# Another order of the score matmuls within a slot, and casts moved to other slots

## The chip, the cores and the metric

The kernel runs on one core of one Trainium2 chip. The metric is the device time of one execution in microseconds (us). The kernel before has a median of 1885.77 us over 3 runs (1883.76 to 1886.52).

## The reference

One pre-norm transformer layer on x of shape (2, 2048, 256) in float32, with 16 heads of 16 features. Only the attention part is touched by the change:

```python
x = x + attn(layernorm(x));  x = x + ffn(layernorm(x))
# attn:
scores = einsum('bhqd,bhkd->bhqk', q, k) / sqrt(16)
decay_mask[h,q,k] = sum_n mix[h,n] * decay[h,n] ** |q - k|      # 2 decays per head
probs = softmax(scores * decay_mask, axis=-1)
out = einsum('bhqk,bhkd->bhqd', probs, v) @ Wo.T + bo
# ffn: ternary weights, relu, 1024 hidden features
```

## The kernel before, in words

Three blocks follow one another: `token_block` (layer norm and the q, k, v projections), `attention_block`, and `ffn_block`. The engines' programs in each block are written out by hand, instruction by instruction, and each engine runs its own in order. They are tied by counting semaphores (`wait_ge`, `then_inc`).

`attention_block` runs 16 **steps** (`STEPS`), one for each batch and pair of heads. A step has 32 **slots** (`SLOTS`): 2 heads by 16 blocks of 128 tokens. Two streams of work run side by side in a slot `s`, and a third behind them:

- **The maxima of the block `s + 12`** (`max_scores` on PE, L1070, and `max_block` on DVE, L960 to L964). TensorE (PE) computes one row block of scores against all 2048 keys, as four items `k` = 0 to 3 of 512 columns each. Items 0 to 2 are one matmul of 512 columns, item 3 is three (256, 128, 128). Each item goes into one bank of `ring`, which has only three banks (`RING = 3`), in turn. VectorE (DVE) takes the maximum of each bank with a reduction and then frees it (`ring_free`). Item n may be written only after item n-3 has been read, so item 3 of a slot waits for item 0 of the same slot, item 0 for item 1 of the slot before, and so on.
- **The exponentials of the tiles `2s` and `2s + 1`.** `scores(t)` (PE, L1101, and L1098 for the diagonal part) fills a tile of 128x1024 scores in one of the two `tile` buffers; ScalarE (ACT) takes its exponential into `probs` (L933). Tile t waits for the exponential of tile t-2 (`exp_done`). In half of the slots the tiles hold the diagonal: three fp16 matmuls and a 128-column fp32 transpose (L1098) for each tile. In the other half a tile is two matmuls of 512 columns.
- **The products of the slot before** (`products(s - 1)`, PE, L1117): eight fp32 matmul instructions.

A **unit** is 8 slots. In slot 4 of a unit (`RED_SLOT`) DVE reduces the maxima once more (L973). In slot 5 (`TURN_SLOT`) ACT repeats them (`repeat_max`, L913), PE transposes them into one more ring bank behind the products (`turn_max`, L1084, "the turn" below), and DVE splits them (`split_max`, L982 to L987), before it goes on to the maxima of the next slot. SyncE (SP) then loads them into the q operand.

Beside this the operands of the next pair of heads are built (`PairBuilder`): ten chunks c = 0 to 9. GpSimd (POOL) multiplies a chunk by its decay factors (`multiply`, L176), ACT casts it to fp16 (`cast`, L184), and POOL takes the rest that fp16 lost (`rest`, L190). POOL's order is rest 0, rest 1, product 2, product 3, rest 2, product 4, rest 3, and so on to product 9, rest 8, rest 9, with `diag_minus_max` (L870) between them. ACT makes cast c behind the exponentials of slot `hi_slot[c]`. A cast of c >= 2 waits for the product c, and ACT with it. When all ten rests are done, SP loads the last parts of the new q and k operands; item 3 of the maxima of slot 20 is the first that needs them. In the last step nothing is built, and slots 20 to 31 have no maxima.

Of the kernel before, what the change touches and what calls it, by code (L numbers as in the profile page):

```python
# [603 lines left out]
LEAD = UNIT_SLOTS + 4  # L604
# [17 lines left out]
def ring_item(slot, k):  # L622

    turns = sum(1 for s in range(min(slot, 0), max(slot, 0)) if s % UNIT_SLOTS == TURN_SLOT and s >= 1 - UNIT_SLOTS)
    return ITEMS * slot + k + (turns if slot > 0 else -turns)
# [7 lines left out]
def score_parts(block, side):  # L633


    at = block * P
    parts = []
    for level, hs in enumerate(LEVELS):
        mate = (at // hs) ^ 1
        for col in range(mate * hs, (mate + 1) * hs, min(hs, 512)):  # L640
            parts.append((level, col, min(hs, 512)))
    parts.append((RAW, at, P))
    return [p for p in parts if side is None or p[1] // HALF == side]


def attention_block(nc, a, keep, builder, scr):
# [5 lines left out]
    with ExitStack() as ctx:  # L652
# [72 lines left out]
            order += [("product", c), ("rest", c - 1)]  # L725
        order.append(("rest", CHUNKS - 1))
        pool_steps = (order[:5], order[5:14], order[14:], [])
        hi_slot = (0, 1, 3, 4, 6, 8, 9, 11, 12, 14)

        @block.sync  # L730
        def _(sp):
# [318 lines left out]
        def _(pe):  # L1050
            def max_scores(slot, b, ks, i, o=0):

                h, q = b // BLOCKS % 2, b % BLOCKS
                q0 = q * P % HALF
                parts = score_parts(q, None)
                banks = [[parts[0]], [parts[1]], [parts[2]], parts[3:]]
                for k in ks:
                    n = ring_item(slot, k)
                    if n + AHEAD_ITEMS - RING + 1 > 0:
                        pe.wait_ge(ring_free, RING_STEP * o + n + AHEAD_ITEMS - RING + 1)  # L1060

                    need = {(0, 0): (k_in[h][0], q_in[h][0][0]), (0, 3): (k_in[h][1], q_in[h][0][1]),
                            (UNIT_SLOTS, 0): (q_in[h][1][0],), (UNIT_SLOTS, 3): (q_in[h][1][1],)}.get((q, k), ())
                    for done in need:
                        pe.wait_ge(done, PART_DMAS * QUADS * (i + 1 + b // SLOTS))
                    if (q, k) == (0, 3):
                        pe.wait_ge(raw_in[h], 2 * PART_DMAS * QUADS * (i + 1 + b // SLOTS))
                    col = 0
                    for j, (level, first, width) in enumerate(banks[k]):
                        last = nc.tensor.matmul(ring[:, n % RING, col:col + width],  # L1070
                                                q_stack[h][0:STACK, q // UNIT_SLOTS, level, q0:q0 + P],
                                                k_stack[h][0:STACK, level, first:first + width],
                                                start=(j == 0), stop=True, skip_group_check=True)
                        if k == ITEMS - 1 and j == 0 and slot >= 0 and slot % BLOCKS == BLOCKS - 1:
                            last.then_inc(stack_free[slot // BLOCKS], 1)
                        col += width
                    last.then_inc(ring_full, 1)

            def turn_max(slot, count, more=True, o=0):

                n = turn_item(slot, more)
                pe.wait_ge(ring_free, RING_STEP * o + n + AHEAD_ITEMS - RING + 1)
                pe.wait_ge(repeated_ready, count)
                nc.tensor.transpose(ring[0:MAXROWS * LO_ROWS, n % RING, 0:P],  # L1084
                                    max_repeated[:].rearrange("p r b -> p (r b)"), ident[:]).then_inc(ring_full, 1)

            def scores(t, o):

                u, kb = t // BLOCKS, t % BLOCKS
                h, half = u // 2, u % 2  # L1090
                pe.wait_ge(exp_done, EXPS * o + t + 1)
                started = set()
                for level, first, width in score_parts(kb, half):
                    col = first - half * HALF
                    bank, at = col // 512, col % 512
                    out = tile[t % 2][:, bank, at:at + width]
                    if level == RAW:
                        last = nc.tensor.matmul(out, diag[h][:, kb], ident[:], is_transpose=True,  # L1098
                                                start=bank not in started, stop=True, skip_group_check=True)
                    else:  # L1100
                        last = nc.tensor.matmul(out, k_stack[h][:, level, kb * P:(kb + 1) * P],  # L1101
                                                q_stack[h][:, half, level, col:col + width],
                                                start=bank not in started, stop=True, skip_group_check=True)
                    started.add(bank)
                last.then_inc(tile_full, 1)

            def products(j, o):


                u = j // UNIT_SLOTS  # L1110
                h = u // 2
                for par in range(2):
                    t = 2 * j + par
                    pe.wait_ge(exp_done, EXPS * o + t + 3)
                    for qt in range(2):
                        row = (2 * par + qt) * ROWS
                        last = nc.tensor.matmul(acc[row:row + ROWS], v_ones[h][:, t % BLOCKS],  # L1117
                                                probs[:, t % 4, qt * 512:(qt + 1) * 512],
                                                start=(j % UNIT_SLOTS == 0), stop=(j % UNIT_SLOTS == UNIT_SLOTS - 1),
                                                skip_group_check=True)  # L1120
                        if j % UNIT_SLOTS == UNIT_SLOTS - 1 and (par, qt) == (0, 1):
                            last.then_inc(probs_used, 1)
                last.then_inc(acc_full if j % UNIT_SLOTS == UNIT_SLOTS - 1 else probs_used, 1)

            def total_weights():
                pe.wait_ge(sums_ready, 2)
                nc.tensor.matmul(ring[:, 0, 0:2], ones[:], abs_sum[:], start=True, stop=True).then_inc(total_ready, 1)
# [24 lines left out]
            def step(i, o, more):  # L1152
                for s in range(SLOTS):
                    ahead = more or s + LEAD < SLOTS
                    if ahead:
                        max_scores(s, s + LEAD, (0, 1), i, o)
                    if s % UNIT_SLOTS == 0:
                        u = s // UNIT_SLOTS
                        pe.wait_ge(rows_in, QUADS * (UNITS * i + u + 1))
                        pe.wait_ge(diag_ready, UNITS * i + u + 2)  # L1160
                    scores(2 * s, o)
                    if ahead:
                        max_scores(s, s + LEAD, (2,), i, o)
                    scores(2 * s + 1, o)
                    if s == SLOTS - 1 and o == STEPS - 1:
                        products(s - 1, o)
                    if ahead:
                        max_scores(s, s + LEAD, (3,), i, o)
                    j = s if s == SLOTS - 1 and o == STEPS - 1 else s - 1
                    if j < 0 and o > 0:  # L1170
                        products(SLOTS - 1, o - 1)
                    if j >= 0:
                        if j % UNIT_SLOTS == 0:
                            pe.wait_ge(acc_free, UNITS * i + j // UNIT_SLOTS + 1)
                        if j % (2 * UNIT_SLOTS) == 0:
                            pe.wait_ge(v_in[j // (2 * UNIT_SLOTS)], QUADS * (i + 1))
                        products(j, o)
                    if s % UNIT_SLOTS == TURN_SLOT and (more or s + UNIT_SLOTS < SLOTS):
                        turn_max(s, UNITS * i + s // UNIT_SLOTS + 2, more, o)
                    if not more and s == TOTAL_SLOT:  # L1180
                        total_weights()
                    if not more and s >= W_SLOT and s < W_SLOT + W_TURNS // 2:
                        for q in range(2):
                            turn_w(2 * (s - W_SLOT) + q)

            for_steps(step)


# [416 lines left out]
```

## Time and profile before

| | |
|---|---|
| median of 3 runs | 1885.77 us |
| the profiled execution: its time, its span | 1886.52 us, 1884.7 us |
| busy over the span: PE, DVE, ACT, POOL | 94%, 84%, 70%, 41% |
| mean granted TensorE clock | 0.965 |
| the 16 attention steps | about 185 to 1700 us of the span |

The span runs from the first to the last instruction, and the time of the execution is 1.8 us more. A row of the timeline has the start in us, the busy time in us, engine, line, operation, output and input with their shapes, and the count of instructions merged into it. Matmuls are pipelined: two that follow one another overlap in these rows, so the distance between their starts is what one costs, not its duration.

### The profile page before, as it was taken

The numbers are of one execution on the slowest core, as the hardware profiler recorded it, in microseconds if no ns is written. First come the engines' busy times: TensorE is split into PE (matmuls) and PEld (weight loads), VectorE is DVE, ScalarE is ACT, GpSimd is POOL, SyncE is SP. The second block draws the span as 40 slices with busy tenths as digits, with TensorE's granted clock in tenths as the row PEclk, the third lists the DMA queues.
The fourth block names the chain that finished last, engine by engine and source line by source line (L and its number), as shares of the span: only waits on it lengthen the run. The fifth ranks groups of instructions, "written<-read, shape, count | busy, mean of one in ns | idle before, by whom it ended". The sixth has DMA issues, their size and how long they took to land. (4 is left out here: it accounts for less than half of the span.)

```text
span 1884.7 us, 32075 instructions
## 1 busy us (share of the span) xinstructions
PE 1772.6 (94%) x11794; PEld 787.5 (42%) x11794; DVE 1584.5 (84%) x3768; ACT 1327.7 (70%) x1518; POOL 781.1 (41%) x403
## 2 busy tenths in 40 slices
PE   6747999999999999999999999999999999985998
PEld 4422444444444444444444444444444444423666
DVE  5667898989898989898989898989898989955785
ACT  2343868686868686868686868686868686672555
POOL 3040909090909090909090909090909090011010
PEclk9875999999999999999999999999999999997999
DMA  6988263636364636363636363636363734307531
GB/s 125 281 266 195 68 157 94 157 93 157 94 157 95 157 95 156 94 157 94 157 93 157 94 156 95 157 95 157 94 157 93 158 93 112 108 21 192 143 93 34
DMA packets 132441, 242.61 MB, mean 129 GB/s; under 512 B 27696, under 2 KB 62896, under 8 KB 122032
## 3 DMA queue, kind: packets, MB, share of 16 engines
q1 hardware_dynamic: 129376, 237.84, 51.7%
q0 software_dynamic: 560, 2.36, 1.3%
q8 instruction: 92, 1.51, 0.3%
q10 hardware_dynamic: 2352, 0.40, 0.1%
q14 instruction: 61, 0.50, 0.1%
HBM read 69.08 MB, written 44.56 MB: 60 GB/s over the span
## 5 line engine op out<-in xcount | busy, mean ns | idle before, releaser
L933 ACT ACTIVATE probs<-tile 128x1024 f32<-128x1024 f32 x1024 | 1000.3, 1023 | 309.5 <-PE tile L1098 164.4
L960 DVE TENSOR_REDUCE part_max<-ring 128x1 f32<-128x512 f32 x1536 | 964.1, 682 | 131.1 <-PE ring L1070 131.1
L1070 PE MATMUL ring<-k_stack,q_stack 96*128 96x512 f16 (+2 forms) x3072 | 715.1, 314 | 25.7 <-DMA q_stack<-lo 16.5
L1101 PE MATMUL tile<-q_stack,k_stack 98*128 98x512 f16 (+2 forms) x2560 | 585.3, 326 | 0.5 <-ACT probs L933 0.2
L1117 PE MATMUL acc<-probs,v_ones 128*32 128x512 f32 x4096 | 546.1, 605 | 0.0
L1070 PEld LDWEIGHTS ring<-k_stack,q_stack 96*128 96x128 f16 x3072 | 265.9, 99 | 531.7 <-DVE part_max L960 386.2
L870 POOL TENSOR_TENSOR diag<-diag,row_max 128x1024 f32<-128x1024 f32 x64 | 121.5, 1899 | 615.9 <-DVE row_max L973 615.9
L1101 PEld LDWEIGHTS tile<-q_stack,k_stack 98*128 98x128 f16 x2560 | 249.5, 98 | 277.4 <-ACT probs L933 8.1
L176 POOL TENSOR_TENSOR decayed<-qk,table_in 128x1024 f32<-128x1024 f32 x128 | 305.5, 2394 | 91.0 <-DMA table_in<-table_scratch 77.5
L962 DVE TENSOR_REDUCE part_max<-ring 128x1 f32<-128x384 f32 x512 | 279.1, 545 | 8.5 <-PE ring L1070 8.5
L190 POOL TENSOR_TENSOR lo<-decayed,hi 128x1024 f16<-128x1024 f32 x120 | 255.5, 2134 | 0.0
L184 ACT CAST hi<-decayed 128x1024 f16<-128x1024 f32 x128 | 133.9, 1046 | 38.1 <-POOL decayed L176 37.7
L964 DVE CUSTOM_DVE_ANT_0 diag<-ring,mask 128x128 f32<-128x128 f32 x512 | 143.4, 280 | 2.0
L1098 PE MATMUL tile<-ident,diag 128*128 128x128 f32 x512 | 142.7, 279 | 0.0
L190 POOL TENSOR_TENSOR lo<-qk,hi 128x1024 f16<-128x1024 f32 x30 | 64.1, 2137 | 186.0 <-ACT hi L184 186.0
L1117 PEld LDWEIGHTS acc<-probs,v_ones 128*32 128x32 f32 x4096 | 80.8, 108 | 56.9 <-issue 3.0
L1374 ACT ACTIVATE h_hi<-up,b_col 128x512 f16<-128x512 f32 x64 | 43.9, 686 | 54.0 <-PE up L1516 53.4
L1444 DVE TENSOR_TENSOR h_lo<-hidden,h_hi 128x512 f16<-128x512 f32 x64 | 50.1, 783 | 31.9 <-ACT hidden L1375 31.3
L1098 PEld LDWEIGHTS tile<-ident,diag 128*128 128x128 f32 x512 | 71.1, 139 | 6.9
L1335 POOL TENSOR_TENSOR x_bias<-x_res,bo_all 128x1024 f32<-128x1024 f32 x8 | 18.8, 2347 | 120.4 <-DVE y L1413 103.2
L1494 PE MATMUL attn<-wot,heads 128*128 128x256 f32 x128 | 32.1, 408 | 19.3 <-DVE heads L1406 19.3
L1375 ACT ACTIVATE hidden<-up,b_col 128x512 f32<-128x512 f32 x64 | 43.7, 682 | 0.0
(142 smaller groups left out, 974.4 us busy)
## 6 DMA issues: line engine op xcount, KB each, us to landing
q_stack<-hi SPq DMA_DIRECT2D x320, 128.0 KB, 3.8
k_stack<-hi SPq DMA_DIRECT2D x128, 256.0 KB, 4.3
q_stack<-lo SPq DMA_DIRECT2D x160, 128.0 KB, 3.0
table_in<-table_scratch SPq DMA_DIRECT2D x64, 256.0 KB, 8.4
k_stack<-lo SPq DMA_DIRECT2D x64, 256.0 KB, 3.8
out_scratch<-heads_out SPq DMA_DIRECT2D x64, 256.0 KB, 2.9
v_scratch<-v_out SPq DMA_DIRECT2D x8, 1024.0 KB, 6.8
q_scratch<-q_out SPq DMA_DIRECT2D x32, 256.0 KB, 4.0
```

Of the source, the lines that this page charges most:

```text
L176: self.nc.gpsimd.tensor_tensor(self.source(c), self.half_view(self.qk[:], level, side), self.factors(level, side), ALU.mult).then_inc(self ...
L184: self.nc.scalar.copy(self.half_view(self.hi[:, level], level, side), self.source(c)).then_inc(self.hi_ready, 1)
L190: ops.tensor_tensor(self.half_view(self.lo[:, level], level, side), self.source(c), self.half_view(self.hi[:, level], level, side), ALU.su ...
L870: nc.gpsimd.tensor_tensor(part, part, row_max[:, half].unsqueeze(2).broadcast_to([P, UNIT_SLOTS, P]), ALU.subtract).then_inc(diag_ready, 1)
L933: nc.scalar.activation(probs[:, t % 4], tile[t % 2][:].rearrange("p a b -> p (a b)"), ACT.Exp, scale=1.0 / (SCALE * SCALE * HEAD_DIM ** 0. ...
L960: nc.vector.tensor_reduce(out[:, k:k + 1], ring_bank(n), AX.X, ALU.max).then_inc(ring_free, 1)
L962: nc.vector.tensor_reduce(out[:, 3:4], ring_bank(n)[:, 0:3 * P], AX.X, ALU.max).then_inc(blocks_seen, 1)
L964: nc.vector.tensor_tensor_reduce(out=diag[h][:, q], in0=ring_bank(n)[:, 3 * P:4 * P], in1=mask[h][:], scale=1.0, scalar=-3.0e38, op0=ALU.m ...
L1070: last = nc.tensor.matmul(ring[:, n % RING, col:col + width], q_stack[h][0:STACK, q // UNIT_SLOTS, level, q0:q0 + P], k_stack[h][0:STACK, ...
L1098: last = nc.tensor.matmul(out, diag[h][:, kb], ident[:], is_transpose=True, start=bank not in started, stop=True, skip_group_check=True)
L1101: last = nc.tensor.matmul(out, k_stack[h][:, level, kb * P:(kb + 1) * P], q_stack[h][:, half, level, col:col + width], start=bank not in s ...
L1117: last = nc.tensor.matmul(acc[row:row + ROWS], v_ones[h][:, t % BLOCKS], probs[:, t % 4, qt * 512:(qt + 1) * 512], start=(j % UNIT_SLOTS = ...
```

## The change

Two edits. On PE the items of the maxima are issued at other places among the scores of the slot: items 0 and 1 behind the first tile instead of ahead of it, and item 2 behind the second tile, together with item 3. The slot's waits for the max rows and the diagonal stay ahead of the first tile. On ACT four of the ten casts move: c = 5 from slot 8 to 7, c = 7 from 11 to 10, c = 8 from 12 to 13, c = 9 from 14 to 15.

```diff
-        hi_slot = (0, 1, 3, 4, 6, 8, 9, 11, 12, 14)
+        hi_slot = (0, 1, 3, 4, 6, 7, 9, 10, 13, 15)
...
                 for s in range(SLOTS):
                     ahead = more or s + LEAD < SLOTS
-                    if ahead:
-                        max_scores(s, s + LEAD, (0, 1), i, o)
                     if s % UNIT_SLOTS == 0:
                         u = s // UNIT_SLOTS
                         pe.wait_ge(rows_in, QUADS * (UNITS * i + u + 1))
                         pe.wait_ge(diag_ready, UNITS * i + u + 2)
                     scores(2 * s, o)
                     if ahead:
-                        max_scores(s, s + LEAD, (2,), i, o)
+                        max_scores(s, s + LEAD, (0, 1), i, o)
                     scores(2 * s + 1, o)
                     if s == SLOTS - 1 and o == STEPS - 1:
                         products(s - 1, o)
                     if ahead:
-                        max_scores(s, s + LEAD, (3,), i, o)
+                        max_scores(s, s + LEAD, (2, 3), i, o)
```

## Rows read from the trace of the kernel before

**Rows 1.** Busy time by engine in one stretch of 95 us of the attention block.
```profile
core 0: us, PE busy (x) PEld busy (x) DVE busy (x) ACT busy (x) POOL busy (x), PEclk, DMA share, GB/s
655.00:750.00 95.00, 94.75 (x651) 39.22 (x649) 85.44 (x210) 74.30 (x83) 47.34 (x22) 1.00 0.54 125
```

**Rows 2.** Timeline of PE, slot 20 of a step, tiles without the diagonal.
```profile
716.23 0.60 PE L1070 MATMUL ring<-k_stack,q_stack 96*128 96x512 f16 x2
...
717.10 0.38 PE L1070 MATMUL ring<-k_stack,q_stack 96*128 96x512 f16 x1
717.32 0.59 PE L1101 MATMUL tile<-q_stack,k_stack 98*128 98x512 f16 x2
717.75 0.39 PE L1070 MATMUL ring<-k_stack,q_stack 96*128 96x256 f16 x3
718.07 1.07 PE L1117 MATMUL acc<-probs,v_ones 128*32 128x512 f32 x8
719.07 0.39 PE L1070 MATMUL ring<-k_stack,q_stack 96*128 96x512 f16 x1
```

**Rows 3.** Timeline of DVE, the same slot: its first reduction, and its last instruction.
```profile
716.65 0.69 DVE L960 TENSOR_REDUCE part_max<-ring 128x1 f32<-128x512 f32 x1 [0.41 <-PE ring L1070]
...
719.13 0.08 DVE L964 DVE_READ_ACCUMULATOR2_ANT part_max<- 128x1 f32 x1
```

**Rows 4.** Timeline of PE's weight loads, the first two of slot 21.
```profile
719.06 0.11 PEld L1070 LDWEIGHTS ring<-k_stack,q_stack 96*128 96x128 f16 x2 [0.84 <-DVE part_max L960]
```

**Rows 5.** Timeline of PE, slot 19, tiles with the diagonal: second tile and item 3.
```profile
714.41 0.54 PE L1101 MATMUL tile<-q_stack,k_stack 98*128 98x512 f16 x3
...
714.91 0.39 PE L1070 MATMUL ring<-k_stack,q_stack 96*128 96x256 f16 x3
```

**Rows 6.** Timeline of PE, the turn of slot 21 and slot 22 behind it.
```profile
721.91 0.30 PE L1084 MATMUL ring<-ident,max_repeated 128*64 128x128 f32 x1
722.04 0.60 PE L1070 MATMUL ring<-k_stack,q_stack 96*128 96x512 f16 x2
...
723.08 0.39 PE L1070 MATMUL ring<-k_stack,q_stack 96*128 96x512 f16 x1
...
723.74 0.39 PE L1070 MATMUL ring<-k_stack,q_stack 96*128 96x256 f16 x3
```

**Rows 7.** Timeline of DVE around the same turn, slot 21 into slot 22.
```profile
721.97 0.08 DVE L964 DVE_READ_ACCUMULATOR2_ANT part_max<- 128x1 f32 x1
722.24 0.28 DVE L982 TENSOR_SCALAR max_rows<-ring 64x128 f16<-64x128 f32 x1 [0.19 <-PE ring L1084]
...
722.87 0.15 DVE L987 COPY scrap<-ring 8x1 f32<-8x1 f32 x1
722.95 0.67 DVE L960 TENSOR_REDUCE part_max<-ring 128x1 f32<-128x512 f32 x1
```

**Rows 8.** Waits over the whole span: who waited for whom, us, times, longest.
```profile
ACT hi L184 <- POOL decayed L176: 37.7, 52, 2.2
...
PE ring L1084 <- ACT max_repeated L913: 3.3, 14, 0.3
```

**Rows 9.** Timeline of PE, starts of the slots 0 and 12 of one step.
```profile
657.02 0.61 PE L1070 MATMUL ring<-k_stack,q_stack 96*128 96x512 f16 x2
...
691.93 0.61 PE L1070 MATMUL ring<-k_stack,q_stack 96*128 96x512 f16 x2
```

**Rows 10.** Timeline of ACT: two casts, and the exponentials of slot 20.
```profile
660.63 1.05 ACT L184 CAST hi<-qk 128x1024 f16<-128x1024 f32 x1
...
692.05 1.05 ACT L184 CAST hi<-decayed 128x1024 f16<-128x1024 f32 x1
...
717.36 1.94 ACT L933 ACTIVATE probs<-tile 128x1024 f32<-128x1024 f32 x2 [0.97 <-PE tile L1101]
```

**Rows 11.** Timeline of POOL: first rest, product 7, rests 8 and 9.
```profile
661.76 2.14 POOL L190 TENSOR_TENSOR lo<-qk,hi 128x1024 f16<-128x1024 f32 x1 [11.79 <-ACT hi L184]
...
689.02 2.35 POOL L176 TENSOR_TENSOR decayed<-qk,table_in 128x1024 f32<-128x1024 f32 x1
...
702.25 4.22 POOL L190 TENSOR_TENSOR lo<-decayed,hi 128x1024 f16<-128x1024 f32 x2
```

**Rows 12.** DMA issues: the last k load of a step, and issues' median time to landing.
```profile
710.56 0.61 SPq L744 DMA_DIRECT2D k_stack<-hi  x1
```
```profile
k_stack<-hi SPq DMA_DIRECT2D x128, 256.0 KB, 4.3
```

## The prediction

> **What bounds the kernel now.** I read the stretches first. In a stretch of the attention block PE is busy for 94.75 of 95 us at a granted clock of 1.00, DVE for 85, ACT for 74, POOL for 47 [rows 1]. The time is thus PE's, and only two things can change it: PE's work, which this change leaves as it is, and the moments in which PE stands. These hardly show as idle time, since matmuls overlap in the rows, so I went by the distances between starts in the timeline.
>
> In a slot without the diagonal, items 0 and 1 take 0.44 us, a tile takes 0.43 (717.32 to 717.75), item 2 takes 0.22, item 3 0.32 and the products 1.00, so the slot takes 719.07 - 716.23 = 2.84 with nothing between [rows 2]. With the diagonal a tile takes 0.50 [rows 5], and a slot 2.97. PE runs without a gap in such slots; 16 of each kind are 93.0 us, and four turns of 0.14 each (721.91 to 722.04 [rows 6]) make 93.5. The steps come about 94.3 apart: with the two losses below, 0.8 us, the slots' sum is 94.3, and 16 such steps are the 1509 us that the block takes. The 0.8 us that PE loses in a step lies in two places:
>
> - Behind a turn. From the turn to item 3 it is 723.74 - 721.91 = 1.83 us [rows 6]; the work between is 0.14 + 0.44 + 2 x 0.43 + 0.22 = 1.66. The 0.17 are item 2's wait for the turn's bank: DVE ends its copy at 723.02 [rows 7], item 2 starts at 723.08 [rows 6]. With the diagonal the longer tile covers part, and 0.11 is lost. Two of each kind: 0.56 a step.
> - The turn of slot 13 waits for ACT's copy of the maxima, in 14 of the steps, 3.3 / 14 = 0.24 us each [rows 8], because ACT stood behind a cast that waited for POOL.
>
> **The change, item by item.** No instruction is added or removed. What moves is the distance between item 0 and item 3, which share a bank.
>
> Before, items 0 and 3 were a whole slot's work apart, 717.75 - 716.23 = 1.52 us [rows 2]. After, between them stand item 1, one tile and item 2: 0.22 + 0.43 + 0.43 with item 0's own 0.22 counted in, that is five matmuls of 512 columns at 0.215 (0.43 for two [rows 2]) = 1.08 us. With the diagonal it is 3 x 0.215 + 0.50 = 1.15.
>
> What item 3 needs in that time: item 0's matmul to the start of its reduction, 716.65 - 716.23 = 0.42; the reduction, 0.69 [rows 3]; from the end of a read to the matmul that waited for it, 723.08 - 723.02 = 0.06 [rows 6, 7]. The sum is 1.17. Before, 0.35 of cover was left. Now item 3 is late by 1.17 - 1.08 = 0.09 us in a slot without the diagonal, and by 1.17 - 1.15 = 0.02 in one with it. DVE can't do better: it is waiting when item 0 comes (idle 0.41 before it [rows 3]), so 1.17 is all latency. And the wait doesn't pay itself back, since PE has no idle time in which to catch up.
>
> - Plain slots without the diagonal: 14 a step, 14 x 0.09 = **+1.26**. Plain ones with it: 14 x 0.02 = **+0.28**.
> - Slots behind a turn, where DVE is late. DVE ends its slot 2.56 us after its first reduction starts (716.65 to 719.21 [rows 3]); in the new order that start is 0.43 + 0.42 = 0.85 behind the slot's start, so DVE ends at 3.41, and the turn, after a slot of 2.93, finds it busy for 0.48 more (before: 721.97 + 0.08, which is 0.14 [rows 6, 7]). The split takes 722.95 - 722.24 = 0.71 to the next reduction, that takes 0.67 [rows 7], and 0.06 go to item 3: 0.48 + 0.71 + 0.67 + 0.06 = 1.92 behind the turn. Its own work brings item 3 there at 0.14 + 0.43 + 1.08 = 1.65, with the diagonal at 1.79. It is late by 0.27 and 0.13 instead of 0.17 and 0.11: four turns cost 0.80 instead of 0.56, **+0.24**. Item 2 now stands behind the second tile and its wait for the turn's bank is covered.
> - The tiles come earlier. Tile 2s ends 0.44 us sooner in its slot, and so ACT's exponentials start sooner (717.36 [rows 10], 1.13 behind the slot's start; new 0.69). An idle ACT of 0.97 a slot takes that up, and PE gains nothing by it in a plain slot. In slot 13 the cast no longer stands ahead of the copy for the turn: **-0.24**.
> - The casts. POOL is one serial chain from rest 0 to rest 9 (661.76 to 706.47 [rows 11]); it starts 0.44 sooner, as the first cast does. Cast 7 goes a slot ahead, to slot 10, but its product is done at 689.02 + 2.35 - 0.44 = 690.93 [rows 11]. ACT stands waiting for it, casts until 691.98 (1.05 [rows 10]), and then makes the first exponential of slot 11 until about 692.9 (two take 1.94, they overlap by 0.1). The first tile of slot 12 needs that one. It would have started at 691.93 [rows 9] (slot 0 at 657.02) plus 0.8 of delay collected by then (seven plain slots at 0.09, the one behind the turn 0.10, three with the diagonal 0.06) = 692.7, and is let go at about 692.95: **+0.2**. And in the new order this tile stands ahead of items 0 and 1, so nothing covers the wait. Cast 5 in slot 7 waits for product 5 in the same way, about 1.1 us; the exponential of slot 8 then ends as the tile of slot 9 starts: nothing, within 0.1. Casts 8 and 9 go later; their waits for POOL of the 37.7 us [rows 8] go, and rest 9 ends about 1.7 us later than 706.47.
> - That delay goes on to SP: the last k load was issued at 710.56 and takes 4.3 us to land [rows 12], so it lands at 714.9, new 716.6. Item 3 of slot 20 needs it at 717.75 [rows 2], new about 718.9. Covered with 2.3 us. If the cover were gone, each us would cost 15.
> - The max rows and diagonal, needed 0.44 sooner by the first tile of a unit, are issued two slots ahead: the split ends at 723.02 [rows 7], its unit begins at 732. Nothing.
>
> Sum for a full step: 1.26 + 0.28 + 0.24 - 0.24 + 0.2 = 1.74 us. Fifteen such are 26.1. The last step has maxima in slots 0 to 19 only and no casts: 7 x 0.09 + 11 x 0.02 + 0.12 for its two turns = 1.0. Together 27.1 us on the profiled execution's 1886.5, which lies 0.7 above the median shown: 1913.6, or 1912.9 by the median. I say 1913.5.
>
> The Trainium skill speaks harder against this change. "TensorE: Matmul & The Clock Gate" says (in "Architectural detail") that the queue can pull a weight load ahead of matmuls that are running, and (in "LDWEIGHTS") that one of 128 columns takes 128 / 1.2 = 107 ns. A load that waits for a late bank can't be pulled ahead, so by these a late item 3 might pay 0.1 us more, and the sum would be near 1963. The trace shows a load at 719.06 with its matmul at 719.07 [rows 4, 2], so it seems to pay about 0.01; that the page also lets a matmul begin before its weights are all in place agrees with this.
>
> **The rivals.**
>
> A, the ring wait isn't there. If item 0's bank came free 0.09 us sooner than I add up, plain slots would cost nothing. POOL would still hold PE to 692.95 at slot 12, 1.0 us later than before, and the turns add 0.2, slot 13 gives back 0.24: 15 x 0.95 = 14, so 1900. Against it: the three terms of 1.17 are each read from a row.
>
> B, faster. The tiles coming first clears PE's own losses: the wait behind the turns (0.56) and the one in slot 13 (0.24) go, 0.8 a step, 1886.5 - 12 = 1874. For it speaks that both waits lie in the order that is changed. It needs item 3 to be released within 1.08 us of item 0 even behind a turn, and POOL's product to be done by the end of slot 10's exponentials; the rows miss the one by 0.09 to 0.27 and the other by some 0.5.
>
> C, no change to be seen: A's ring without POOL's wait, and the turns as they are. It would take both exceptions at once.
>
> D, a late item 3 pays for its weight load. The load takes 0.11 for two [rows 4], 0.1 for one; 32 late items a step at 0.1 add 3.2 x 15 + 2 = 50: 1963. The row against it is that of the load and matmul starting together.
>
> E, something late grows: the loads of the next pair past slot 20, or ACT's waits at slots 7 and 10 larger than reckoned by 0.5 us each. One us a step more gives 1929.
>
> **How the numbers follow.** The forecast holds 0.66, E 0.12, A 0.08, D 0.04, B 0.06, C 0.04. The ends: each of the three terms in 1.17 is read to 0.01, and 0.03 either way in 28 slots is 0.8 us a step, 13 us in all, so the forecast's own range is 1900 to 1927. Eight in ten takes in A below and E above: 1896 to 1931. Faster by over 0.2% (what a measurement of this kernel can tell from no change) is B, 0.06. Within 0.2% is C, 0.04. Slower: 0.90.
>
> **What would show it.** Slots without the diagonal 2.93 apart instead of 2.84; a wait of PE's load for item 3 on the reduction of item 0 in nearly each slot; ACT's exponential starting 0.7 us behind the slot's start; 1.92 from turn to item 3; no wait of the turn in slot 13; more time of ACT's casts waiting for POOL's product 5 and 7, and a PE wait on the exponential in slot 12; steps 96.1 apart. It would be wrong if plain slots stay at 2.84 (A or B), or grow by 0.2 (D).

## The result and the profile after

The changed kernel takes 1915.74 us (median, 1913.74 to 1916.29 in 4 runs) against 1884.97 us in the runs beside it: 1.0161 times as long, with a 95% interval of 1.0143 to 1.0178. It is 30.8 us slower; 27.1 were forecast. The profiled execution spans 1912.9 us.

PE is still busy for nearly all of a stretch, and its clock is the same as in [rows 1]. PE's busy time hardly differs; what does is that in the same 95 us PE got through 16 matmuls fewer, and the other engines through less as well (columns as there):

```profile
655.00:750.00 95.00, 94.36 (x635) 35.84 (x632) 83.39 (x207) 72.21 (x82) 47.41 (x22) 1.00 0.53 123
```

So again the distances between starts tell, not the busy time. PE's timeline of the changed kernel, slot 20 of a step, which answers to [rows 2]:

```profile
725.04 0.60 PE L1101 MATMUL tile<-q_stack,k_stack 98*128 98x512 f16 x2
725.48 0.60 PE L1070 MATMUL ring<-k_stack,q_stack 96*128 96x512 f16 x2
725.92 0.59 PE L1101 MATMUL tile<-q_stack,k_stack 98*128 98x512 f16 x2
726.35 0.69 PE L1070 MATMUL ring<-k_stack,q_stack 96*128 96x512 f16 x4
726.97 1.06 PE L1117 MATMUL acc<-probs,v_ones 128*32 128x512 f32 x8
727.97 0.39 PE L1101 MATMUL tile<-q_stack,k_stack 98*128 98x512 f16 x1
```

Items 2 and 3 take 0.62 us here (726.35 to 726.97); in [rows 2] they took 0.22 and 0.32. The slot is 2.93 us long instead of 2.84. The reduction of item 0 in the same slot, from VectorE's timeline, and the weight load of item 3, from that of PE's loads:

```profile
725.90 0.69 DVE L960 TENSOR_REDUCE part_max<-ring 128x1 f32<-128x512 f32 x1 [0.37 <-PE ring L1070]
```
```profile
726.64 0.22 PEld L1070 LDWEIGHTS ring<-k_stack,q_stack 96*128 96x128 f16 x3 [0.41 <-DVE part_max L960]
```

This is the wait itself: item 0 starts at 725.48, its reduction at 725.90 and ends at 726.59, and item 3's load goes at 726.64. From item 0 to item 3 are 1.17 us, in the kernel before 1.52 [rows 2]. The load, which in other places runs ahead of its matmul, stood for 0.41 us until VectorE had read the bank. Item 2 streams in most of that time, so PE itself loses 0.09.

All slots were measured in this way. The table has the mean distance from the products of one slot to those of the next, over 15 steps, worked out from the starts in each trace; slots that are not shown are like the plain ones of their kind, but for slot 11 of e3 (2.95). The runs e1 to e8 are told below.

| slot | before | after | e1 | e2 | e3 | e4 | e5 | e6 | e7 | e8 |
|---|---|---|---|---|---|---|---|---|---|---|
| plain, no diagonal | 2.84 | 2.93 | 2.93 | 2.84 | 2.84 | 2.84 | 2.84 | 2.84 | 2.84 | 2.93 |
| plain, diagonal | 2.97 | 3.00 | 3.00 | 2.97 | 2.97 | 2.97 | 2.97 | 2.97 | 2.97 | 3.00 |
| 6 and 22 (behind a turn) | 3.15 | 3.15 | 3.15 | 3.15 | 2.96 | 3.26 | 3.15 | 3.09 | 3.09 | 3.15 |
| 9 | 2.84 | 3.38 | 2.93 | 3.58 | 2.84 | 2.84 | 2.84 | 2.84 | 2.84 | 2.93 |
| 12 | 2.97 | 3.26 | 3.00 | 3.44 | 2.97 | 2.97 | 2.97 | 2.97 | 2.97 | 3.17 |
| 14 (behind slot 13's turn) | 3.46 | 3.16 | 3.15 | 3.21 | 3.44 | 3.29 | 3.21 | 3.39 | 3.10 | 3.15 |
| 16 | 2.97 | 3.00 | 3.08 | 2.97 | 3.17 | 3.45 | 2.97 | 3.07 | 2.97 | 3.00 |
| 30 (behind a turn) | 3.21 | 3.16 | 3.16 | 3.21 | 3.10 | 3.29 | 3.21 | 3.10 | 3.10 | 3.15 |
| a step | 94.33 | 96.33 | 95.71 | 95.28 | 94.08 | 94.94 | 94.07 | 94.14 | 93.74 | 95.80 |

A step is 2.00 us longer. From the first products of the block to the last it is 30.8 us more, 0.85 of them in the last step, and so much is the difference of the medians too. The spans of the two profiles differ by 28.2 only, since the first products of this execution started 2.4 us sooner (188.1 against 190.5). Part of that lay ahead of slot 0. In slots 0 and 1 PE ran at a mean granted clock of 0.77 in this execution (184 to 188 us) where it had 0.50 in the one before; why it rose sooner stays open.

Behind the turn (slot 22), PE and then VectorE, to be read against [rows 6, 7]:

```profile
730.90 0.30 PE L1084 MATMUL ring<-ident,max_repeated 128*64 128x128 f32 x1
731.04 0.60 PE L1101 MATMUL tile<-q_stack,k_stack 98*128 98x512 f16 x2
```
```profile
731.31 0.08 DVE L964 DVE_READ_ACCUMULATOR2_ANT part_max<- 128x1 f32 x1
731.31 0.28 DVE L982 TENSOR_SCALAR max_rows<-ring 64x128 f16<-64x128 f32 x1
...
732.01 0.67 DVE L960 TENSOR_REDUCE part_max<-ring 128x1 f32<-128x512 f32 x1
```

And the waits of the changed kernel (who waited for whom, us, times, longest), of which [rows 8] has those of before:

```profile
ACT hi L184 <- POOL decayed L176: 60.7, 66, 2.2
...
ACT heads_out L924 <- PE acc L1117: 22.4, 48, 1.2
...
PE tile L1101 <- ACT probs L933: 8.8, 30, 0.4
```

The last is new: twice in each of 15 steps PE stands waiting for ScalarE. The middle one is new too, and nobody had forecast it. The wait of the turn for ScalarE's copy is gone from the list.

### The profile page after: what moved, and what is told of

It is laid out like the page before. It is cut to its first block and busy times, and to the rows that moved or that the text cites. A ratio compares the mean times of both kernels' runs of the same rounds, so it can differ in the third digit from the quotient of the medians.

```text
span 1912.9 us, 32075 instructions
## 1 busy us (share of the span) xinstructions
PE 1793.8 (94%) x11794; PEld 747.2 (39%) x11794; DVE 1582.7 (83%) x3768; ACT 1322.7 (69%) x1518; POOL 782.0 (41%) x403
## 5 line engine op out<-in xcount | busy, mean ns | idle before, releaser
L1070 PE MATMUL ring<-k_stack,q_stack 96*128 96x512 f16 (+2 forms) x3072 | 661.1, 314 | 26.0 <-DMA q_stack<-lo 16.5
L1101 PEld LDWEIGHTS tile<-q_stack,k_stack 98*128 98x128 f16 x2560 | 211.7, 98 | 570.5 <-ACT probs L933 342.3
L924 ACT COPY heads_out<-acc 128x512 f32<-128x512 f32 x64 | 37.5, 586 | 22.4 <-PE acc L1117 22.4
```

## The experiments

**e1, the new order alone** (casts in the old slots):

```diff
-        hi_slot = (0, 1, 3, 4, 6, 7, 9, 10, 13, 15)
+        hi_slot = (0, 1, 3, 4, 6, 8, 9, 11, 12, 14)
```

> The new order of the items, with the casts in their old slots. Theory R (ring): item 3 waits for the reduction of item 0 in every slot, whatever the casts do: plain slots stay at 2.93 and 3.00 us, which is 14 x 0.09 + 14 x 0.03 = 1.7 us a step; the turns as in the changed kernel (-0.1), the turn of slot 13 no longer late (-0.25), and no wait for an exponential in slots 9 and 12 (the moved casts 5 and 7 make those). Steps about 95.7 instead of 94.35 and 96.4: some 21 us over the kernel before, ratio 1.011. Rival C (casts): the moved casts cause the loss; then this is at 1.000 with plain slots at 2.84. Rival F (a tile ahead of the items has nothing to cover its wait for ACT): slots 9 and 12 lose their 0.5 and 0.3 us here too, ratio 1.016.

Measured: 1906.37 us, ratio 1.0116 (1.0099 to 1.0133); steps 95.71, plain slots 2.93 and 3.00, slots 9 and 12 plain, slot 13's turn on time though cast 8 stands where it stood. That is theory R to the hundredth. Theory C falls, and so does F for those two slots. A little of F is left: slot 16 is 0.08 longer than plain, behind cast 9 in slot 14.

**e2, the moved casts alone** (the order of the kernel before):

```diff
-        hi_slot = (0, 1, 3, 4, 6, 8, 9, 11, 12, 14)
+        hi_slot = (0, 1, 3, 4, 6, 7, 9, 10, 13, 15)
```

> The casts moved, with the old order of the items. Theory R with the casts as a second cause: plain slots stay at 2.84 and 2.97; PE waits for the exponential that stands behind cast 5 (first tile of slot 9) and behind cast 7 (first tile of slot 12), since POOL's products come at the same time whatever PE does: about 0.5 us each, slot 13's late turn goes (-0.25). Steps 95.1, 11 us over the kernel before, ratio 1.006. Rival C: 1.016, the whole loss. Rival F: the old order has items 0 and 1 ahead of the tile, so that they cover the wait: ratio 0.998.

Measured: 1899.20 us, ratio 1.0076 (1.0059 to 1.0092); steps 95.28. The waits are in the slots that were named, and larger in slot 9: 0.74, and 0.47 in slot 12. ScalarE's timeline around cast 5 in this run, and PE's first tile of slot 9:

```profile
686.44 1.05 ACT L184 CAST hi<-decayed 128x1024 f16<-128x1024 f32 x1 [1.52 <-POOL decayed L176]
687.40 1.93 ACT L933 ACTIVATE probs<-tile 128x1024 f32<-128x1024 f32 x2
```
```profile
688.47 0.61 PE L1101 MATMUL tile<-q_stack,k_stack 98*128 98x512 f16 x2 [0.33 <-ACT probs L933]
...
689.38 0.60 PE L1101 MATMUL tile<-q_stack,k_stack 98*128 98x512 f16 x2
```

ScalarE stands 1.52 us for POOL's product, casts for 1.05, and only then makes the first exponential of slot 8 (687.40), which the first tile of slot 9 needs. The second tile then waits for the second exponential: 0.91 us lie between the starts of the two tiles, where a tile and item 2 are 0.65, so it waits 0.26.

The two edits are not additive: this one costs 1.21 us a step in the slots 9 and 12 alone, but 0.71 together with the new order. The first tile of slot 9 waits about the same in both, 0.50 here (due at 687.53 + 0.44) and 0.49 in the changed kernel, where PE comes to the slot 0.48 us later but to the tile 0.44 sooner in it. The difference is the second tile's wait: in the new order two items stand between the tiles, 0.87 us of work instead of 0.65, and that covers nearly all of it. It is the same in slot 12.

**e3, the wait's cause taken away**: the new order with the casts in their old slots, and VectorE's reduction of item 0 reads 128 of its 512 columns (the kernel leaves out three quarters of item 0's maximum).

```diff
-                        nc.vector.tensor_reduce(out[:, k:k + 1], ring_bank(n), AX.X, ALU.max).then_inc(ring_free, 1)
+                        src = ring_bank(n)[:, 0:P] if k == 0 else ring_bank(n)
+                        nc.vector.tensor_reduce(out[:, k:k + 1], src, AX.X, ALU.max).then_inc(ring_free, 1)
```

> The new order, the casts in their old slots, and VectorE's reduction of item 0 reads 128 of its 512 columns (three quarters of item 0's maximum are left out; PE's matmuls are the same). Theory R: the reduction takes about 0.3 us instead of 0.69, item 0's bank is free about 0.8 us behind its matmul instead of 1.17, and item 3, which comes 1.08 behind, doesn't wait: plain slots back at 2.84 and 2.97, and the wait behind a turn almost gone; steps about 93.6, 12 us under the kernel before, ratio 0.993. Rival F or any cost of the order itself (a weight load that isn't covered, a bank conflict): plain slots stay near 2.93.

Measured: 1875.49 us, ratio 0.9950 (0.9933 to 0.9967); steps 94.08. Plain slots are back at 2.84 and 2.97 with every matmul in the changed kernel's place. PE's items 2 and 3 in this run:

```profile
710.26 0.60 PE L1071 MATMUL ring<-k_stack,q_stack 96*128 96x512 f16 x4
710.79 1.07 PE L1118 MATMUL acc<-probs,v_ones 128*32 128x512 f32 x8
```

0.53 instead of 0.62. So the wait is VectorE's reduction of item 0 and nothing in the order itself. The step misses the 93.6 expected, by waits that belong to the casts in their old slots: the turn of slot 13 is late (slot 14 takes 3.44), since it starts 0.14 behind the end of ScalarE's copy as in the kernel before, and slots 11 and 16 are 0.1 and 0.2 longer, behind casts. POOL's chain is not made shorter by a faster PE. The time of the whole kernel says less than the steps here: of the 9.3 us that it gains on the kernel before, 4.1 lie in the steps. Most of the rest is gained ahead of them, where the maxima of the first 12 blocks are made with the same short reduction (PE issues them in 33.1 us instead of 37.3).

**e4, item 3 behind the products** (new order, old casts):

```diff
                     if ahead:
-                        max_scores(s, s + LEAD, (2, 3), i, o)
+                        max_scores(s, s + LEAD, (2,), i, o)
...
                         products(j, o)
+                    if ahead:
+                        max_scores(s, s + LEAD, (3,), i, o)
```

> The new order but item 3 behind the products, the casts in their old slots. Theory R: item 3 now comes 2.1 us behind item 0 and doesn't wait, plain slots 2.84 and 2.97; VectorE ends its slot later, so the slots behind a turn lose 0.1 to 0.2 us as before, the late turn of slot 13 goes: steps about 94.1, ratio 0.998. If what costs is that a tile stands first in the slot, plain slots stay at 2.93. Rival: item 3 so late makes VectorE the one that others wait for, and slots grow to over 2.9 by item 0 or 1 of the next slot.

Measured: 1893.79 us, ratio 1.0048 (1.0032 to 1.0064). Plain slots are 2.84 and 2.97, as theory R has it: distance alone cures the wait. Steps 94.94 and not 94.1, for two reasons that the table shows: slots behind a turn are 0.1 longer, as VectorE reduces item 3 only behind the turn and splits late, and slot 16 loses 0.48 behind cast 9. Its first tile:

```profile
706.22 0.54 PE L1101 MATMUL tile<-q_stack,k_stack 98*128 98x512 f16 x3 [0.33 <-ACT probs L933]
```

**e5, casts 8 and 9 alone moved** (old order):

```diff
-        hi_slot = (0, 1, 3, 4, 6, 8, 9, 11, 12, 14)
+        hi_slot = (0, 1, 3, 4, 6, 8, 9, 11, 13, 15)
```

> The kernel before with casts 8 and 9 alone moved, from the slots 12 and 14 to 13 and 15 (casts 5 and 7 stay in 8 and 11). The good half of the edit of the casts: ScalarE no longer stands behind cast 8 ahead of the copy for the turn of slot 13, so that turn is on time (-0.25 us a step), and nothing else changes: steps 94.08, 3.7 us under the kernel before, ratio 0.998. Rival: the late turn has another cause, and the ratio is 1.000; or rest 9, now 1.7 us later, delays the loads for slot 20: over 1.000, with a wait of PE on k_stack's DMA.

Measured: 1881.26 us, ratio 0.9982 (0.9973 to 0.9991); steps 94.07. Slot 14 gains the 0.25 and no other slot moves.

**e6, item 0 ahead of the first tile** (old casts; from the changed kernel):

```diff
+                    if ahead:
+                        max_scores(s, s + LEAD, (0,), i, o)
...
                     scores(2 * s, o)
                     if ahead:
-                        max_scores(s, s + LEAD, (0, 1), i, o)
+                        max_scores(s, s + LEAD, (1,), i, o)
```

> Item 0 ahead of the first tile, item 1 behind it, items 2 and 3 behind the second tile, casts in their old slots. Theory R: item 3 comes 1.5 us behind item 0, more than the 1.17 it needs, so plain slots are back at 2.84 and 2.97 though the tiles still stand earlier and items 2 and 3 together; behind a turn item 0 is early again and item 2 late, so that these slots lose 0.11 and 0.0 instead of 0.17 and 0.11; the late turn of slot 13 stays, or a wait of up to 0.2 us takes its place in slot 16. Steps 94.1 to 94.3, ratio 0.997 to 1.000. Rival: items 2 and 3 side by side, or a tile between items 0 and 1, cost by themselves: plain slots over 2.87.

Measured: 1881.98 us, ratio 0.9984 (0.9975 to 0.9993); steps 94.14. One item put ahead of one tile takes the whole loss of the plain slots back. Behind a turn 0.06 and 0.11 are gained. Slot 13's turn stays late (slot 14 takes 0.30 more than slot 30, before 0.25), and slot 16 has a wait of 0.10 that the kernel before doesn't have.

**e7, e6 with casts 8 and 9 in the slots 13 and 15.**

```diff
-        hi_slot = (0, 1, 3, 4, 6, 8, 9, 11, 12, 14)
+        hi_slot = (0, 1, 3, 4, 6, 8, 9, 11, 13, 15)
```

> The item order of the run before with casts 8 and 9 in the slots 13 and 15: the version that should beat both kernels. Theory R and the casts together: plain slots 2.84 and 2.97, turns 3.09 and 3.10, no late turn and no wait in slot 16: steps 93.9, 6 to 7 us under the kernel before, ratio 0.996. Rival: POOL's chain takes back what PE gains, ratio 0.999.

Measured: 1876.81 us, ratio 0.9958 (0.9944 to 0.9972); steps 93.74 against 93.5 of pure work. It beats both kernels, the one before by 8 us. A slot and the slot behind a turn in PE's timeline:

```profile
712.22 0.39 PE L1070 MATMUL ring<-k_stack,q_stack 96*128 96x512 f16 x1
712.45 0.60 PE L1101 MATMUL tile<-q_stack,k_stack 98*128 98x512 f16 x2
...
713.54 0.60 PE L1070 MATMUL ring<-k_stack,q_stack 96*128 96x512 f16 x4
714.07 1.06 PE L1117 MATMUL acc<-probs,v_ones 128*32 128x512 f32 x8
715.07 0.39 PE L1070 MATMUL ring<-k_stack,q_stack 96*128 96x512 f16 x1
...
717.90 0.30 PE L1084 MATMUL ring<-ident,max_repeated 128*64 128x128 f32 x1
718.04 0.38 PE L1070 MATMUL ring<-k_stack,q_stack 96*128 96x512 f16 x1
...
719.35 0.72 PE L1070 MATMUL ring<-k_stack,q_stack 96*128 96x512 f16 x4
```

Items 2 and 3 follow one another here too, and take 0.53 (713.54 to 714.07). From item 0 (712.22) to item 3 (0.22 behind 713.54) are 1.54 us, and the 1.17 fit in.

**e8, the failed step put right**: the changed kernel with cast 0 ahead of ScalarE's copy of the products in slot 0.

```diff
+                    if more and s == 0:
+                        cast(0, i + 1)
                     if s % UNIT_SLOTS == 0 and (s > 0 or o > 0):
                         take_unit(s // UNIT_SLOTS - 1)
-                    for c in range(CHUNKS):
+                    for c in range(1, CHUNKS):
```

> The changed kernel with cast 0 ahead of ScalarE's copy of the products in slot 0. In the changed kernel that copy waits for PE's products, which did not move, so cast 0 and POOL's whole chain start as late as before, and not 0.44 us sooner as I had reckoned. If that is the step that failed, here the chain starts some 1.0 us sooner, cast 5 in slot 7 waits less for its product, and PE's wait in slot 9 (0.45 us) goes; the wait in slot 12 (0.26) shrinks or goes: steps 95.7 to 95.9 instead of 96.33, ratio 1.011 to 1.013 instead of 1.016. Rival: POOL isn't what holds slot 9, and the steps stay at 96.3.

Measured: 1907.25 us, ratio 1.0119 (1.0103 to 1.0136), 8.5 us under the changed kernel; steps 95.80. ScalarE's timeline in slot 0, and PE's first tile of slot 9:

```profile
665.49 1.05 ACT L184 CAST hi<-qk 128x1024 f16<-128x1024 f32 x1
666.43 0.60 ACT L924 COPY heads_out<-acc 128x512 f32<-128x512 f32 x1
```
```profile
688.78 1.06 PE L1119 MATMUL acc<-probs,v_ones 128*32 128x512 f32 x8
689.77 0.61 PE L1103 MATMUL tile<-q_stack,k_stack 98*128 98x512 f16 x2
```

The cast now follows the exponentials at once, and the tile of slot 9 follows the products after 0.99, with no wait. Slot 9 gains 0.45 and slot 12 0.09. The first rest on POOL comes 1.04 us sooner behind the start of slot 0 (3.72 instead of 4.76), but it then waits for cast 1: from the second rest on the chain is 0.55 sooner and not the 1.0 expected, which is close to the 0.44 that the prediction had counted on.

## Why the forecast held, and where it didn't

**What bounds the kernel: right.** The sum of 93.5 for PE's work and 0.8 of waits gives 94.3, and 94.33 were measured; the same work plus waits that the table places in single slots gives every other step in it. Only the cross-check with 1509 us was wrong: the last step, with no maxima in slots 20 to 31, is some 8 us shorter than the others (86.4), so the 16 steps are about 1501. The forecast doesn't rest on it.

**The wait of item 3: right, and nearly all of the result.** 1.17 against 1.08 and 1.15 gave 0.09 and 0.02; measured are 0.091 and 0.026, which is 1.64 of the 2.00 us a step. e3 shows that it is the reduction, e4 and e6 that it is the distance. Rival A (no such wait) is ruled out by e1, and rival D (a late item pays for its weight load) by the trace: item 3 takes 0.33 with its late load (726.64 to 726.97) and 0.32 with an early one [rows 2]. "TensorE: Matmul & The Clock Gate" of the Trainium skill, "Architectural detail", lets a matmul begin before its weights are all loaded, and the trace agrees: a load of 0.10 cost 0.01.

**Behind a turn: wrong in size, +0.24 forecast, -0.09 measured.** I let VectorE's split begin when the last accumulator read was done, 0.48 us behind the turn. The rows of after show the two starting together at 731.31, 0.41 behind it: the read's 0.08 overlap with what follows. Item 3 is then due 0.07 to 0.08 sooner in each of four slots. That is 1.84 behind the turn and not 1.92. VectorE's instructions overlapped in the trace of before too (the copy of 0.15 starts at 722.87 and the next reduction at 722.95 [rows 7]), and I had not carried it over.

**Slot 13's turn: right in size, but with two causes of which either is enough**, -0.24 forecast, -0.25 measured. e5 shows that the moved casts do it; of the two it is cast 8 that stood ahead of ScalarE's copy. The new order does it as well: in e1 cast 8 is in its old slot and the turn is on time. In e3, the same order without the waits for item 0, the turn is late again, so in e1 it seems to be PE that comes later to the turn.

**The casts: the step that failed** is "it starts 0.44 sooner, as the first cast does". ScalarE's timeline of slot 0, first in the kernel before, then in the changed one:

```profile
660.15 0.59 ACT L924 COPY heads_out<-acc 128x512 f32<-128x512 f32 x1
660.63 1.05 ACT L184 CAST hi<-qk 128x1024 f16<-128x1024 f32 x1
```
```profile
667.66 0.59 ACT L924 COPY heads_out<-acc 128x512 f32<-128x512 f32 x1 [0.45 <-PE acc L1117]
668.14 1.05 ACT L184 CAST hi<-qk 128x1024 f16<-128x1024 f32 x1
```

Between the exponentials and cast 0 stands the copy of the products, which waits for PE's last products of the unit. Those stayed where they were in the slot. The exponentials came sooner, and the copy gave the gain back as a wait of 0.45 us. From the start of slot 0 to the first rest on POOL it is 4.76 us after (slot 0 starts at 664.50, the rest at 669.26) and was 4.74 before [rows 9, 11]. POOL's chain was thus 0.44 later than I reckoned, and that showed where I had written "nothing, within 0.1". ScalarE, then PE, in the changed kernel:

```profile
689.84 1.04 ACT L184 CAST hi<-decayed 128x1024 f16<-128x1024 f32 x1 [1.65 <-POOL decayed L176]
690.79 1.93 ACT L933 ACTIVATE probs<-tile 128x1024 f32<-128x1024 f32 x2
```
```profile
691.86 0.61 PE L1101 MATMUL tile<-q_stack,k_stack 98*128 98x512 f16 x2 [0.42 <-ACT probs L933]
692.30 0.60 PE L1070 MATMUL ring<-k_stack,q_stack 96*128 96x512 f16 x2
692.77 0.60 PE L1101 MATMUL tile<-q_stack,k_stack 98*128 98x512 f16 x2
```

The cast waits 1.65 for product 5, where I had 1.1, and slot 9 loses 0.45 a step; rival E had named such a wait at slot 7. e8 removes it, and of the other slots only 12 moves.

Slot 12 lost 0.26 against 0.2 forecast, and that this is so near is luck: POOL's product 7 came 0.44 later than reckoned, but PE came later as well, by the 0.45 that it had lost in slot 9. e8 bears this out: with the chain 0.55 sooner and slot 9's 0.45 gone, slot 12 gains only 0.09. The two misses, 0.33 too much behind the turns and 0.5 too little at the casts, partly cancel, so that the total (1.74 against 2.00) is nearer than its parts by luck too.

**Rival B** (the tiles ahead clear PE's own waits) named real waits, but they go by another order than this one: e7 gets 0.59 of the 0.8 us a step, with item 0 first. In the steps of none of the runs did PE wait for the loads of slot 20, or for the max rows.

## What to carry to other kernels

With a ring of few buffers, write down for each item what must happen before its bank is free (start of the producer to start of the reader, the read, the release), and compare it with the work that the producer's program puts between the two users of the bank: here 0.44 us of order turned 0.35 us of cover into a wait of 0.09 in each of some 220 slots. When one instruction is said to come sooner, look at every wait that stands between it and the next step of its chain, also those for work that does not move. And a slower chain on another engine sets a floor in absolute time: a cast moved ahead of its product makes everything queued behind it wait.

## What the runs showed of the hardware

- VectorE's read of the accumulator (0.08 us) took no time of its own ahead of the split in the new order: both start at 731.31, and so it is in all but one of this run's turns.
- A weight load of 0.10 us whose bank came late cost PE 0.01 us: in the plain slots without the diagonal item 3 takes 0.325 us in the new order and 0.314 in the old (medians).
- PE's load is shown idle for 0.84 us ahead of the first item of a slot in the kernel before, "until" VectorE [rows 4]. In the changed kernel the same 0.84 stand ahead of the first tile, "until" ScalarE, as in this row; both stand while the products stream, and are no wait of PE, as the first matmul of the slot follows the products after 1.00 in both (718.07 to 719.07 [rows 2], 726.97 to 727.97):

```profile
727.97 0.11 PEld L1101 LDWEIGHTS tile<-q_stack,k_stack 98*128 98x128 f16 x2 [0.84 <-ACT probs L933]
```
